# First layer of a two-layer graph network: the last block but one summed two batches per step, the last block's rows scaled on VectorE, the chunks' first ranks read earlier

## Chip, cores, metric

The kernel runs on one core of one Trainium2 chip. The metric is the time of one execution on the device in microseconds (us); the median of three runs before the change is 6664.16 us.

## What is computed

Two graph layers over the same 12,500 nodes (64 features each) and 400,000 edges sorted by target node `dst`; each layer is followed by a residual sum and a layer norm. The change touches only the first layer, an attention layer:

```python
z = h @ fc_w.T
es = z @ a_src
ed = z @ a_dst
e = leaky_relu(es[src] + ed[dst], negative_slope=0.01)
emax = zeros.at[dst].max(e)
w = exp(e - emax[dst])
denom = zeros.at[dst].add(w)
alpha = w / denom[dst]
h_out = zeros.at[dst].add(alpha[:, None] * z[src])
x = layernorm(x + h_out)
```

The second layer sums `x[src]` and the edges' 32 attributes by `dst`, divides by the in-degree and applies two weight matrices. The sums of the raw edge attributes by `dst`, which only the second layer needs, are taken in the first layer's pass too.

## The kernel before

**Tiles, batches, blocks.** 128 edges are a tile; 4 tiles (`QT`) a batch; 28 batches (`BB`) or 112 tiles a block. There are 28 blocks (`NB`), numbered 0 to 27; the last, number 27, has only 101 tiles. A node has a rank, its place among the nodes that own edges, and because the edges are sorted a batch touches at most 512 neighbouring ranks. What is summed for a rank stands in `acc`, one column per rank.

**Two stages, one block apart.** A block is first *scored*, later *summed*. POOL (`gather_block`, L629) fetches `x[src]` for each tile by an indirect DMA, 16 tiles per semaphore `gathered[k]`, into one half of `Gt`; even blocks use half 0, odd blocks half 1. POOL does this in order and nothing else but one more gather a block.
- Scoring batch i of a block: PE `spread_hi` (L1386) spreads the high part of `dst`; ACT `onehot_of_hi` makes a one-hot of it in two activations (L1601, L1604); PE `choose_hi` (L1397, 12 matmuls) picks `ed`; DVE `scores` multiplies the gathered rows (L949), picks four tiles (L943, four times) and reduces (L956).
- After a block's 28 batches are scored, `maxima` (from L974 on, DVE and PE in turns) finds the running maxima and `weights` (ACT, L1620) takes the exponentials `WD`.
- Summing batch i: `scale_rows` multiplies the four tiles' rows by their weights, on ACT (L1612, four activations of 128x64); DVE `weigh` copies the weights (L965) and builds the one-hot `U` (L966); SP `load_attr` (L504) loads the edges' attributes beside them in `SR`; PE `sum_batch` clears a bank (L1316) and adds four tiles (L1318, eight matmul records); ACT `evacuate` (L1592, L1593) copies the bank into `acc`.

**Order.** The order of every engine is written out by hand, with semaphores between them. In the step of block b, which is written as a loop of 28 equal turns, each turn sums one batch of block b and scores one batch of block b+1. `SR`, `U` and the banks `MPb` have two buffers each, so batch n waits until batch n-2 is summed (`agg`), and so does the attribute load of batch n on SP, which serves its queue in order. The step of block 26 is the last of this kind. Block 27 is then summed alone: in each turn ACT scales batch i+1 and evacuates batch i, and DVE weighs.

**The end of the layer.** In block 27's turns SP also loads `x` by nodes (L383, one transfer of 224 KB every second turn). Behind all of them SP stores the first rank of each chunk of 128 nodes, `rk_i`, to DRAM (L540), waits for it, and reads it back as a row `rkrow` (L542). ACT waits for `rkrow`, loads seven ranks into registers (L1659) and copies their windows of `acc` (`stage_windows`, L1664), with which the way from ranks to nodes begins.

Of the kernel before, what the change touches and what calls it, by code (L numbers as in the profile page):

```python
# [16 lines left out]
ALU = mybir.AluOpType  # L17
# [5 lines left out]
P = 128  # L23
BT = 112
GT = 16
QT = 4
# [22 lines left out]
def gnn_layers(nc, x, src, dst, edge_attr, fc_w, attn_w, msg_w, msg_b, self_w, self_b, out):  # L49
# [56 lines left out]
    with ExitStack() as ctx:  # L106
# [308 lines left out]
        def _(sp):  # L415
# [83 lines left out]
            def load_attrs(attr):  # L499
# [27 lines left out]
                for k in range(BB - 2):  # L527
                    load_attr((NB - 1) * BB + k, k % 2, QT if k < BB - 3 else 1)
                    if k % 2 == 0 and k // 2 < NCG - 1:
                        move_nodes(sp, x, False, ld_x, k // 2 * CG, CG)  # L530
                move_last(sp, x, False, ld_x)
# [6 lines left out]

            sp.wait_ge(rk_set, 1)
            sp.dma_start(rk_dram, rk_i[:, :]).then_inc(rk_st, 16)  # L540
            sp.wait_ge(rk_st, 16)
            sp.dma_start(rkrow[0:1, :], rk_dram.rearrange("c o -> o c")).then_inc(rk_ld, 16)  # L542
# [150 lines left out]
        def _(v):  # L693
# [266 lines left out]
            def weigh(b, i, sl):  # L960

                n = b * BB + i
                q0 = i * QT
                v.wait_ge(agg, n + 1)
                v.tensor_copy(SR[:, sl, :, D:C0], WD[:, bass.ds(q0, QT), :])  # L965
                v.tensor_tensor(U[:, sl, :, :], iota[:, :].unsqueeze(1).to_broadcast([P, QT, P]),  # L966
                                rel[:, bass.ds(b * BT + q0, QT)].unsqueeze(2).to_broadcast([P, QT, P]),
                                ALU.is_equal).then_inc(onehots, 1)
# [74 lines left out]
            def sum_and_score(b, empty=0, has_list=False, kept=False):  # L1043
# [7 lines left out]
                for k in range(NG):  # L1051
                    if has_list and k == NG // 2:
                        begin_list(b, kept)
                    alone(v, gathered[k], (b + 2) * GT * 16 - (empty * 16 if k == NG - 1 else 0))
# [20 lines left out]
            sum_and_score(NB - 2, BT - LASTQ)  # L1075
# [16 lines left out]
            with v.Fori(0, BB // 2 - 1) as i:  # L1092
                for sl in range(2):
                    weigh(NB - 1, i * 2 + sl, sl)
# [211 lines left out]
        def _(t):  # L1306
# [151 lines left out]
            with t.Fori(NL, NB - 1) as b:  # L1458
                sum_and_choose(b, False)
# [117 lines left out]
        def _(a):  # L1577
# [62 lines left out]
            with a.Fori(0, NB - 1) as b:  # L1640
# [7 lines left out]
            scale_rows(NB - 1, 0, 0)  # L1648
            with a.Fori(0, BB // 2 - 1) as i:
                for sl in range(2):  # L1650
                    scale_rows(NB - 1, i * 2 + sl + 1, 1 - sl)
                    evacuate(MPb[sl], CS, (NB - 1) * BB + i * 2 + sl, mp_free)
# [94 lines left out]
```

## Time and profile before

| | |
|---|---|
| median of 3 runs | 6664.16 us (6661.47 to 6667.22) |
| the profiled execution, its time | 6672.78 us |
| its span, first to last instruction | 6669.6 us |
| mean granted TensorE clock | 0.831 |
| POOL busy | 4768.8 us (72%) |
| PE matmul busy | 4624.0 us (69%) |
| DVE busy | 4169.7 us (63%) |
| ACT busy | 3982.5 us (60%) |
| block 26's step begins | about 4037 us |
| block 27's sums alone | about 4164 to 4224 us |
| second layer | about 4360 us to the end |

Times in the trace are counted from the span's start. A row of the timeline gives the start, the duration of the whole piece, the engine, the source line, the operation, what is written and read, the number of instructions, and in brackets how long the engine had been idle before it and whose end released it. The granted clock is a share of 2.4 GHz: 1.00 is 2.4 GHz and 0.50 is 1.2 GHz. PEld is the weight load that goes with a matmul.

### The profile page before, as it was taken

How to read it: one execution, taken by the hardware profiler on the slowest of the kernel's cores; microseconds unless marked ns; L12 is line 12 of the kernel's file. 1: busy time of each engine (PE TensorE's matmuls, PEld its weight loads, DVE VectorE, ACT ScalarE, POOL GpSimd, SP SyncE). 2: the span in 40 equal slices, each digit the busy share in tenths (PEclk: the TensorE clock that was granted, in tenths of full speed). 3: DMA queues.
4: the chain of work that ended last, by engine and by line, in shares of the span. 5: the costliest groups of instructions: out<-in, count | busy, mean ns of one | idle time of the engine just before them, and what ended most of it. 6: DMA issues, size and time to landing. Idle time of an engine off the chain costs nothing.

```text
span 6669.6 us, 179384 instructions
## 1 busy us (share of the span) xinstructions
PE 4624.0 (69%) x37698; PEld 3684.0 (55%) x37699; DVE 4169.7 (63%) x17839; ACT 3982.5 (60%) x9925; POOL 4768.8 (72%) x4793
## 2 busy tenths in 40 slices
PE   2555665665566565556556667779898989898997
PEld 1444554544445444445444455756666667666667
DVE  4745555554555555455555566677777777777776
ACT  0555665665566566556656666567666666666672
POOL 6577777777777777777777776177777767777772
PEclk9877777787778787777878777699999999999996
DMA  2222222222222222222222222211111111111111
GB/s 68 44 39 39 40 41 41 40 41 39 39 41 41 40 41 40 39 40 41 41 40 41 40 41 37 46 26 27 29 27 27 27 27 27 27 26 28 26 27 29
DMA packets 664699, 243.07 MB, mean 36 GB/s; under 512 B 572106, under 2 KB 587764, under 8 KB 664002
## 3 DMA queue, kind: packets, MB, share of 16 engines
q0 software_dynamic: 152112, 158.10, 12.4%
q1 hardware_dynamic: 511989, 78.71, 6.7%
q8 instruction: 167, 2.74, 0.2%
q14 instruction: 431, 3.53, 0.2%
HBM read 221.91 MB, written 14.53 MB: 35 GB/s over the span
## 4 chain that ended last, share of the span: by engine, by line
issue 31%; PE 28%; DVE 16%; ACT 12%; ACTq 7%; DVEq 5%; POOL 1%; another core or an unknown queue 1%; SPq 0%; DMA 0%; POOLq 0%
PE MP L1318 6%; DVE acc L1184 5%; ACT rank_rows_t L1601 5%; PE MP L1511 3%; ACT L L1612 3%; PE MP L1500 3%; DVE rank_rows_t L1206 3%; DVEq L1172 3%; PE EDP L1397 3%; ACTq L1612 3%; PE EDP L1494 2%; ACTq L1582 2%; PE MP L1316 2%; PE HB L1494 1%; ACT acc L1593 1%
## 5 line engine op out<-in xcount | busy, mean ns | idle before, releaser
L629 POOL DMA_INDIRECT arena<-in_x_dram,idxg x3125 | 3073.4, 983 | 1021.2 <-issue 969.0
L681 POOL DMA_INDIRECT arena<-x_by_node,pair x1589 | 1616.4, 1017 | 596.7 <-issue 476.9
L943 DVE SCALAR_TENSOR_TENSOR L<-iota,loT,EDP 128x128 f32<-128x128 f32 x3136 | 958.7, 342 | 710.2 <-PE EDP L1397 704.4
L1316 PE MATMUL MP<-zrow 1*99 1x512 bf16 x782 | 348.2, 445 | 1303.0 <-DVE U L966 841.9
L1500 PE MATMUL MP<-arena 128*128 128x192 bf16 x9457 | 1205.6, 248 | 0.3 <-ACT arena L1697 0.3
L1592 ACT ACTIVATE acc<-MP 99x511 f32 x782 | 466.6, 597 | 1185.1 <-PE MP L1318 1040.7
L1318 PE MATMUL MP<-U,L 128*99 128x128 f32 x6256 | 1040.1, 318 | 0.0
L1697 ACT ACTIVATE arena<-EDP 128x392 bf16<-128x392 f32 x1536 | 765.3, 499 | 380.8 <-PE EDP L1494 363.9
L1318 PEld LDWEIGHTS MP<-U,L 128*99 128x99 f32 x6256 | 850.5, 193 | 205.5 <-issue 205.5
L1500 PEld LDWEIGHTS MP<-arena 128*128 128x128 bf16 x9457 | 868.1, 99 | 167.4 <-issue 8.6
L1697 ACT ACTIVATE arena<-HB 128x392 bf16<-128x392 f32 x1536 | 742.1, 497 | 314.4 <-PE HB L1494 303.4
L1316 PEld LDWEIGHTS MP<-zrow 1*99 1x99 bf16 x782 | 96.9, 124 | 1405.4 <-DVE U L966 819.9
L1612 ACT ACTIVATE L<-arena,WD 128x64 f32 x3132 | 822.9, 334 | 20.2 <-ACT acc L1626 19.5
L1397 PE MATMUL EDP<-EDp,rank_rows_t 98*128 98x128 bf16 x9408 | 785.5, 243 | 15.0 <-ACT rank_rows_t L1604 9.7
L1397 PEld LDWEIGHTS EDP<-EDp,rank_rows_t 98*128 98x128 bf16 x9408 | 688.9, 111 | 57.4 <-ACT rank_rows_t L1604 21.1
L1206 DVE TENSOR_SCALAR rank_rows_t<-L,pair 128x784 bf16<-128x784 f16 x1544 | 655.7, 425 | 0.0
L1184 DVE TENSOR_TENSOR acc<-MP,acc 64x128 f32 x1592 | 442.8, 278 | 297.5 <-issue 200.3
L1601 ACT ACTIVATE rank_rows_t<-HB,nhi 98x512 bf16<-98x512 f32 x784 | 539.3, 688 | 143.9 <-PE HB L1386 143.7
L1494 PE MATMUL HB<-rank_rows_t,arena 128*128 128x392 bf16 x1536 | 478.0, 331 | 177.5 <-DVE rank_rows_t L1206 168.0
L1604 ACT ACTIVATE rank_rows_t<-rank_rows_t,onesr 98x512 bf16<-98x512 bf16 x784 | 565.8, 722 | 25.6
L1494 PE MATMUL EDP<-rank_rows_t,arena 128*128 128x392 bf16 x1536 | 520.2, 339 | 43.1 <-DVE rank_rows_t L1206 41.3
L966 DVE TENSOR_TENSOR U<-iota,arena 128x512 f32<-128x512 f32 x782 | 538.3, 688 | 0.4 <-issue 0.3
(285 smaller groups left out, 5872.7 us busy)
## 6 DMA issues: line engine op xcount, KB each, us to landing
arena<-in_x_dram,idxg POOLq DMA_INDIRECT x3125
L<-in_edge_attr_dram SPq DMA_DIRECT2D x781, 64.0 KB
arena<-x_by_node,pair POOLq DMA_INDIRECT x1589, 2.5
tile_lists<-lsb SPq DMA_DIRECT2D x25, 128.0 KB, 2.5
acc<-in_x_dram SPq DMA_DIRECT2D x1, 3104.0 KB
pair<-tile_lists SPq DMA_DIRECT2D x96, 32.0 KB
arena<-in_x_dram SPq DMA_DIRECT2D x13, 224.0 KB
x_by_node<-arena SPq DMA_DIRECT2D x13, 224.0 KB
```

Source lines behind the costliest of these rows:

```text
L629: g.indirect_dma_start(Gt[:, half * BT + k * GT + j, :], None, x[:, :], bass.IndirectOffsetOnAxis(ap=idxg[:, half, k * GT + j:k * GT + j + ...
L681: g.indirect_dma_start(ring[:, s % 2 * GT + j, :], None, x1_dram[:, :], bass.IndirectOffsetOnAxis(ap=lst_idx[:, s, 2 * GT + j:2 * GT + j + ...
L943: return v.scalar_tensor_tensor(out=selj[:, j, :], in0=iota[:, :], scalar=loT[:, bass.ds(q0 + j, 1)], in1=EDb[sl][:, j, :], op0=ALU.is_equ ...
L1184: v.tensor_tensor(a, bank, a, ALU.add).then_inc(acc_add, 1)
L1206: v.tensor_scalar(OHk[:, k:NBUF + u + 1:NBUF + u - k, :], iotak[:, :].rearrange("p (n k) -> p n k", n=2), lst[:, s, u:u + 1], None, ALU.is ...
L1318: mm = t.matmul(bank[0:cols, bass.ds(offs[j], P)], r, U[:, sl, j, :], start=False, stop=(j == len(rows) - 1), skip_group_check=True)
L1397: mm = t.matmul(EDb[sl][:, j, :], OH[:, sl, j * P:(j + 1) * P], EDp[:, c, :], start=(c == 0), stop=(c == 2))
L1494: t.matmul(KB[u % len(KB)], OHl[:, u % GT, :], OHk[:, u % NBUF if u < GT else NBUF + u - GT, :], start=True, stop=True).then_inc(counted, 1)
L1500: mm = t.matmul(SB, A[half][:, h, :], X[:, half * HH + h, :], start=(half == 0 and h == 0), stop=(half == 1 and h == HH - 1), skip_group_c ...
L1601: a.activation(HY[:, sl, :], HBb[sl][0:NHI, :], ACT.Abs, bias=nhi[0:NHI, 0:1]).then_inc(hb_used, 1)
L1612: w = a.activation(SR[:, sl, j:j + 1, 0:D], Gt[:, bass.ds((b % 2) * BT + i * QT + j, 1), :], ACT.Copy, scale=WD[:, k, 0:1].rearrange("p t ...
L1697: a.activation(A[half][:, :, k * W:(k + 1) * W], KB[u % len(KB)].rearrange("p (h r) -> p h r", r=W), ACT.Copy).then_inc(evicted, 1)
```

## The change

Three edits, all between the start of block 26's step and the start of the way to the nodes.

1. *Block 26's step.* In each of its first 14 turns two batches of block 26 are summed beside one scored batch of block 27; in the last 14 turns there is only the scoring. The turns are written out, not looped. (The copy of `idxg`, which no gather used any more, goes.)
2. *Block 27's sums.* `weigh` now scales the rows itself on DVE, one product of 128x256, and counts `rows_scaled`; ACT only evacuates.
3. *SP.* The store of `rk_i` goes behind the attribute load of batch 7 of block 27, the read-back behind that of batch 13, instead of behind everything.

```diff
--- before.py
+++ after.py
@@ -528,6 +528,12 @@
                     load_attr((NB - 1) * BB + k, k % 2, QT if k < BB - 3 else 1)
                     if k % 2 == 0 and k // 2 < NCG - 1:
                         move_nodes(sp, x, False, ld_x, k // 2 * CG, CG)
+                    if k == 7:
+                        sp.wait_ge(rk_set, 1)
+                        sp.dma_start(rk_dram, rk_i[:, :]).then_inc(rk_st, 16)
+                    if k == 13:
+                        sp.wait_ge(rk_st, 16)
+                        sp.dma_start(rkrow[0:1, :], rk_dram.rearrange("c o -> o c")).then_inc(rk_ld, 16)
                 move_last(sp, x, False, ld_x)
 
             sp.wait_ge(ea_ones, 1)
@@ -535,11 +541,6 @@
                 load_attrs(at_sorted)
             with sp.Else():
                 load_attrs(at_given)
-
-            sp.wait_ge(rk_set, 1)
-            sp.dma_start(rk_dram, rk_i[:, :]).then_inc(rk_st, 16)
-            sp.wait_ge(rk_st, 16)
-            sp.dma_start(rkrow[0:1, :], rk_dram.rearrange("c o -> o c")).then_inc(rk_ld, 16)
 
             with sp.Fori(0, NCG - 1) as c7:
                 alone(sp, norm_s[0], (c7 + 1) * 2)
@@ -957,11 +958,14 @@
                 pick(2)
                 pick(3).then_inc(ed_free, 1)
 
-            def weigh(b, i, sl):
+            def weigh(b, i, sl, scales=False):
 
                 n = b * BB + i
                 q0 = i * QT
                 v.wait_ge(agg, n + 1)
+                if scales:
+                    v.tensor_tensor(SR[:, sl, :, 0:D], Gt[:, bass.ds((b % 2) * BT + q0, QT), :],
+                                    WD[:, bass.ds(q0, QT), 0:1].to_broadcast([P, QT, D]), ALU.mult).then_inc(rows_scaled, 1)
                 v.tensor_copy(SR[:, sl, :, D:C0], WD[:, bass.ds(q0, QT), :])
                 v.tensor_tensor(U[:, sl, :, :], iota[:, :].unsqueeze(1).to_broadcast([P, QT, P]),
                                 rel[:, bass.ds(b * BT + q0, QT)].unsqueeze(2).to_broadcast([P, QT, P]),
@@ -1040,7 +1044,7 @@
                 v.tensor_copy(key, L_K.rearrange("e (i k) -> e i k", k=GT)).then_inc(list_out, 1)
                 v.tensor_copy(lsb[:, :, GT:2 * GT], L_L.rearrange("e (i k) -> e i k", k=GT)).then_inc(list_out, 1)
 
-            def sum_and_score(b, empty=0, has_list=False, kept=False):
+            def sum_and_score(b, has_list=False, kept=False):
 
                 row_forms(b + 1)
                 if has_list:
@@ -1051,7 +1055,7 @@
                 for k in range(NG):
                     if has_list and k == NG // 2:
                         begin_list(b, kept)
-                    alone(v, gathered[k], (b + 2) * GT * 16 - (empty * 16 if k == NG - 1 else 0))
+                    alone(v, gathered[k], (b + 2) * GT * 16)
                     if k < NG - 1:
                         with v.Fori(0, GB // 2) as i:
                             for sl in range(2):
@@ -1072,7 +1076,17 @@
             with v.Fori(DC, NL) as b:
                 sum_and_score(b, has_list=True)
             sum_and_score(NL)
-            sum_and_score(NB - 2, BT - LASTQ)
+            row_forms(NB - 1)
+            weigh(NB - 2, 0, 0)
+            for i in range(BB):
+                if i % GB == 0:
+                    k = i // GB
+                    alone(v, gathered[k], NB * GT * 16 - ((BT - LASTQ) * 16 if k == NG - 1 else 0))
+                for j in (i * 2 + 1, i * 2 + 2):
+                    if j < BB:
+                        weigh(NB - 2, j, j % 2)
+                scores(NB - 1, i, i % 2)
+            maxima(NB - 1)
             v.wait_ge(list_st, (NL + 1) * 16)
             v.memset(r0s, 0).then_inc(second_set, 1)
 
@@ -1091,7 +1105,7 @@
             v.tensor_scalar(rk_i[:, :], chunk_f[:, 2:3], chunk_f[:, 1:2], None, ALU.mult).then_inc(rk_set, 1)
             with v.Fori(0, BB // 2 - 1) as i:
                 for sl in range(2):
-                    weigh(NB - 1, i * 2 + sl, sl)
+                    weigh(NB - 1, i * 2 + sl, sl, scales=True)
 
             def rows_of_ranks(L, g, k):
 
@@ -1455,8 +1469,17 @@
 
             with t.Fori(0, NL) as b:
                 sum_and_choose(b, True)
-            with t.Fori(NL, NB - 1) as b:
-                sum_and_choose(b, False)
+            sum_and_choose(NL, False)
+            row_forms(NB - 1)
+            spread_hi(NB - 1, 0, 0)
+            for i in range(BB):
+                if i + 1 < BB:
+                    spread_hi(NB - 1, i + 1, (i + 1) % 2)
+                if i < BB // 2:
+                    for sl in range(2):
+                        sum_batch(NB - 2, i, sl)
+                choose_hi(NB - 1, i, i % 2)
+            maxima(NB - 1)
             with t.Fori(0, BB // 2 - 1) as i:
                 for sl in range(2):
                     sum_batch(NB - 1, i, sl)
@@ -1637,7 +1660,7 @@
                     scale_rows(b, i + 1, 1 - sl)
                 evacuate(MPb[sl], CS, b * BB + i, mp_free)
 
-            with a.Fori(0, NB - 1) as b:
+            with a.Fori(0, NB - 2) as b:
                 scale_rows(b, 0, 0)
                 with a.Fori(0, BB // 2 - 1) as i:
                     for sl in range(2):
@@ -1645,10 +1668,17 @@
                 choose_and_sum(b, BB - 2, 0, False)
                 choose_and_sum(b, BB - 1, 1, True)
                 weights(b + 1)
-            scale_rows(NB - 1, 0, 0)
+            scale_rows(NB - 2, 0, 0)
+            for i in range(BB):
+                onehot_of_hi(NB - 1, i, i % 2)
+                for j in (i * 2, i * 2 + 1):
+                    if j + 1 < BB:
+                        scale_rows(NB - 2, j + 1, (j + 1) % 2)
+                    if j < BB:
+                        evacuate(MPb[j % 2], CS, (NB - 2) * BB + j, mp_free)
+            weights(NB - 1)
             with a.Fori(0, BB // 2 - 1) as i:
                 for sl in range(2):
-                    scale_rows(NB - 1, i * 2 + sl + 1, 1 - sl)
                     evacuate(MPb[sl], CS, (NB - 1) * BB + i * 2 + sl, mp_free)
             a.wait_ge(mp_free, NB * BB - 2 + 2)
             a.wait_ge(rk_ld, 16)
```

On ACT, in block 26's step, one turn and the start of the next. `arena,WD` are the rows and their weights, `MP` the bank that is emptied, `HB` what `spread_hi` wrote. Before (the body of the loop; the numbers of `scale_rows` and `evacuate` are L1612 and L1592):

```order
L1612 ACTIVATE L<-arena,WD 128x64
L1612 ISA
L1612 ACTIVATE L<-arena,WD 128x64
L1582 ISA
L1582 TENSOR_LOAD rank_rows_t
L103 REGISTER_ALU
L1592 ISA
L1592 ACTIVATE acc<-MP 99x511
L1593 ISA
L1593 ACTIVATE acc<-MP,acc 99x1
L1599 REGISTER_ALU
L1601 ACTIVATE rank_rows_t<-HB,nhi 98x512
```

Now:

```order
L1624 ACTIVATE rank_rows_t<-HB,nhi 98x512
L1627 ACTIVATE rank_rows_t<-rank_rows_t,onesr 98x512
L1635 ACTIVATE L<-arena,WD 128x64 x4
L1605 TENSOR_LOAD rank_rows_t
L1615 ISA
L1615 ACTIVATE acc<-MP 99x511
L1616 ISA
L1616 ACTIVATE acc<-MP,acc 99x1
L1635 ACTIVATE L<-arena,WD 128x64 x4
L1605 TENSOR_LOAD rank_rows_t
L1615 ISA
L1615 ACTIVATE acc<-MP 99x511
```

A one-hot pair is followed by two scalings and two evacuations where there was one of each, and the register instructions between the four scalings are gone, since the turns are written out.

On DVE, at the start of block 27's sums. Before:

```order
L1091 TENSOR_SCALAR rk_i<-chunk_f 98x1
L1092 UNCONDITIONAL_BRANCH
L1092 ISA
L965 ISA
L965 COPY L<-WD 128x4x2
L966 ISA
L966 TENSOR_TENSOR U<-iota,arena 128x512
```

Now:

```order
L1105 TENSOR_SCALAR rk_i<-chunk_f 98x1
L1106 UNCONDITIONAL_BRANCH
L1106 ISA
L967 ISA x2
L967 TENSOR_TENSOR L<-arena,WD 128x4x64
L969 COPY L<-WD 128x4x2
L970 ISA
L970 TENSOR_TENSOR U<-iota,arena 128x512
```

The product of 128x4x64 stands ahead of the copy and the one-hot in every turn, and ACT's four scalings are gone from that loop.

On SP, in block 27's sums, batches 6 to 12 (`in_edge_attr` into `L` is the attribute load, `in_x` into `arena` the load of `x`; SP waits before each attribute load for the sum two batches back):

```order
 L383 DMA arena<-in_x_dram 128x7x64
-L504 DMA L<-in_edge_attr_dram 128x4x32 x2
-L383 DMA arena<-in_x_dram 128x7x64
-L504 DMA L<-in_edge_attr_dram 128x4x32 x2
-L383 DMA arena<-in_x_dram 128x7x64
-L504 DMA L<-in_edge_attr_dram 128x4x32 x2
-L383 DMA arena<-in_x_dram 128x7x64
-L504 DMA L<-in_edge_attr_dram 128x4x32 x2
+L504 DMA L<-in_edge_attr_dram 128x4x32
+L533 DMA first_rank_of_chunk<-rk_i 98x1
+L504 DMA L<-in_edge_attr_dram 128x4x32
+L383 DMA arena<-in_x_dram 128x7x64
```

The store (L533) now stands between two attribute loads; further on the read-back stands behind batch 13 in the same way, and nothing stands behind the last load of `x` any more.

## Rows read from the trace of the kernel before

**Rows 1.** The page, costliest groups: POOL's gathers of `x[src]`; busy, mean ns, idle before.

```profile
L629 POOL DMA_INDIRECT arena<-in_x_dram,idxg x3125 | 3073.4, 983 | 1021.2 <-issue 969.0
```

**Rows 2.** Who waited for whom, 4000 to 4160 us: total, times, longest, in us.

```profile
DVE L L965 <- DMA arena<-in_x_dram,idxg: 18.2, 3, 7.3
```

**Rows 3.** Timeline: block 27's gathers on POOL, and DVE's last wait for them.

```profile
4128.46 0.95 POOL L629 DMA_INDIRECT arena<-in_x_dram,idxg  x1 [0.31 <-issue]
4128.88 0.17 DVE L965 COPY L<-WD 128x8 f32 x1 [5.45 <-DMA arena<-in_x_dram,idxg]
4129.71 1.15 POOL L629 DMA_INDIRECT arena<-in_x_dram,idxg  x1 [0.30 <-issue]
4132.41 0.94 POOL L629 DMA_INDIRECT arena<-in_x_dram,idxg  x1 [0.30 <-issue]
```

**Rows 4.** Stretches: PE, PEld, DVE, ACT, POOL busy us (instructions), granted clock, DMA.

```profile
4050.00:4080.00 30.00, 23.16 (x223) 19.55 (x221) 22.33 (x109) 26.53 (x72) 22.99 (x24) 0.94 0.26 45
4080.00:4110.00 30.00, 19.60 (x127) 16.49 (x127) 12.14 (x58) 17.20 (x46) 22.99 (x24) 0.69 0.21 38
4177.00:4224.00 47.00, 35.74 (x189) 25.89 (x189) 16.53 (x40) 37.50 (x128) 0.00 (x0) 0.86 0.41 80
```

**Rows 5.** Timeline of ACT, one turn of block 26's step at the high clock.

```profile
4045.69 0.69 ACT L1601 ACTIVATE rank_rows_t<-HB,nhi 98x512 bf16<-98x512 f32 x1
4047.04 1.05 ACT L1612 ACTIVATE L<-arena,WD 128x64 f32 x4
4048.41 0.60 ACT L1592 ACTIVATE acc<-MP 99x511 f32 x1 [0.32 <-issue]
4049.05 0.69 ACT L1601 ACTIVATE rank_rows_t<-HB,nhi 98x512 bf16<-98x512 f32 x1
```

**Rows 6.** Timeline of PE, one turn of the same step at the low clock.

```profile
4134.01 0.66 PE L1316 MATMUL MP<-zrow 1*99 1x512 bf16 x1
4136.42 1.49 PE L1397 MATMUL EDP<-EDp,rank_rows_t 98*128 98x128 bf16 x12
4137.70 0.63 PE L1386 MATMUL HB<-hib,identb 112*98 112x128 bf16 x4
4138.27 0.66 PE L1316 MATMUL MP<-zrow 1*99 1x512 bf16 x1
```

**Rows 7.** Timeline of DVE in block 0, scored alone: two batches' first products.

```profile
235.21 0.42 DVE L949 TENSOR_TENSOR L<-arena,vsb 128x256 f32<-128x256 f32 x1
236.94 0.42 DVE L949 TENSOR_TENSOR L<-arena,vsb 128x256 f32<-128x256 f32 x1
```

**Rows 8.** Timeline: block 27's scoring is over; block 27's sums begin.

```profile
4155.41 0.27 DVE L974 TENSOR_TENSOR L<-es,ed 128x112 f32<-128x112 f32 x1
4164.52 0.66 PE L1316 MATMUL MP<-zrow 1*99 1x512 bf16 x1 [2.93 <-DVE U L966]
```

**Rows 9.** Timeline: block 27's sums at the high clock, SP and PE.

```profile
4213.83 2.63 SPq L504 DMA_DIRECT2D L<-in_edge_attr_dram  x2
4214.60 0.12 PEld L1316 LDWEIGHTS MP<-zrow 1*99 1x99 bf16 x1 [1.02 <-DMA L<-in_edge_attr_dram]
4214.95 1.12 PE L1318 MATMUL MP<-U,L 128*99 128x128 f32 x8
4216.45 0.39 PE L1316 MATMUL MP<-zrow 1*99 1x512 bf16 x1 [0.38 <-ACT L L1612]
4218.69 0.12 PEld L1316 LDWEIGHTS MP<-zrow 1*99 1x99 bf16 x1 [1.02 <-DMA L<-in_edge_attr_dram]
```

**Rows 10.** The chain that ended last, after block 27's sums: start, us, what.

```profile
4219.41 5.74 DMA first_rank_of_chunk<-rk_i
4225.17 2.28 DMA rkrow<-first_rank_of_chunk
```

**Rows 11.** Timeline of ACT: last evacuation, first staged window; and L1659's register loads, min/median/max ns.

```profile
4223.65 0.26 ACT L1593 ACTIVATE acc<-MP,acc 99x1 f32 x1
4228.65 1.50 ACT L1664 ACTIVATE arena<-acc 66x128 f32 x7 [4.75 <-issue]
...
L1659 ACTq TENSOR_LOAD <-rkrow x8: 976/1538/2120, 4227.5 to 4268.5; - x8
```

## The prediction

> **What bounds the kernel now.** I read the page first. Over the whole first layer POOL issues 3125 gathers at 983 ns with 0.3 us of idle between two [rows 1], and the other engines wait for it; the change leaves POOL alone, so only what lies after the point where POOL stops being the bound can be won. The list of waits around block 26's step says where that point is: DVE waits three times for gathered rows of block 27, 18.2 us in all [rows 2]. The timeline shows the last of these waits: the rows of batches 20 to 23 have landed at 4128.88 [rows 3]. POOL's last gather starts at 4132.41, one every 1.25 to 1.4 us. The last tile of batch 23 is five gathers earlier, about 4126.1, so a gather lands 2.8 us after its start and the last one at 4135.2. These instants stay, since the gathers of block 27 wait for nothing in block 26's step. From 4128.9 on the time is that of eight batches scored and summed (4128.9 to 4155.4, 26.5 us), the maxima (9.1 us to the first sum at 4164.52 [rows 8]), block 27's sums, and the way to `rkrow`, ending with the first staged window at 4228.65 [rows 11]. All behind it, ranks to nodes and the second layer, moves with that window. So the gain is the shift of the instant 4228.65.
>
> **Edit 1, two sums per turn.** What has to be known is how fast the new turns are and whether scoring is ready when the gathers land.
> At the high clock a turn is set by ACT: 3.36 us from one-hot to one-hot, of which 1.35 are the one-hot pair and 2.01 scaling and evacuation [rows 5]. A turn with two sums is 1.35 + 2 x 2.01 = 5.37 us. The chain across engines is shorter: from the end of the odd sum, evacuation 0.6, one-hot pair 1.35, scaling 1.05 and the next odd sum 1.5 us, with 0.4 us of hand-overs, make 4.9. At the low clock PE sets it: sum 2.41, picks 1.28, spread 0.57 [rows 6], so two sums give 2 x 2.41 + 1.85 = 6.67 us. In a dense stretch of the same step the clock was 0.94 [rows 4], that is low for 12% of the time: about 5.5 us a turn.
> The step begins at about 4037 at the low clock; one low-clock turn later, at 4044, its first picks end. Thirteen more turns of 5.5 are 71.5, and DVE's picks 1.4: 4117. No gather holds these turns: batch 12 is scored at about 4105 and its rows land near 4088. Then only scoring is left. Block 0, scored alone, shows its price: 1.73 us a batch on DVE [rows 7]; at the low clock PE needs 1.85 [rows 6]. Six batches bring us to 4127.5 and batch 20, which has to wait until 4128.9. So POOL decides by 1.4 us, and the end of scoring is 4128.9 + 8 x 1.73 = 4142.7 at the high clock and 4143.7 at the low one. I take the low one, since in the stretch before, which held such waits, the clock fell to 0.69 [rows 4]. Against 4155.4 that is **11.7 us**; more than 12.7 is impossible, whatever the double turns cost.
> Attribute loads: in a double turn the same buffer comes up every 5.37 us, of which a sum takes 1.5; a load may take 3.9 us. The rows of block 27's sums show 2.6 [rows 9]. Nothing lost.
> The dropped `idxg` copy lay beside PE's spread: nothing.
>
> **Edit 2, rows scaled on DVE.** In block 27's sums ACT is busy 37.5 of 47 us at a clock of 0.86 [rows 4] and PE's odd sums are released by it, so it looks like the bound. But look at the even sums. One starts at 4214.60, ends at 4216.07, and the next in the same buffer starts at 4218.69, released by the attribute load, which SP could not issue before 4216.07: 2.6 us of load and 1.5 of sum, 4.09 us for two batches [rows 9]. The odd ones do the same: issued at 4213.83, summed at 4216.45, 2.62. With two buffers, sum and load in turn give 4.09 us for two batches, and that is what runs today. ACT and the load are tied, and taking ACT away leaves the load. At the low clock PE is back to back with 2 x 2.41 + hand-over, again unchanged. I put the saving at **0**, between 0 and the bounds below. DVE needs 0.35 for the product (same shape as L949, 0.42 with overlap [rows 7]), so `weigh` grows to 1.2 us, hidden under a load of 2.6. Only before the first sum is there no cover: **0.35 us lost**. If the load's cover were gone, those 0.35 us would stand in each batch.
>
> **Edit 3, first ranks.** Today the store is issued at 4219.41 behind everything, takes 5.74, the read-back 2.28 [rows 10], then ACT's register load, and the first window comes 4.75 us after the last evacuation [rows 11]. Now the store goes out some 19 batches earlier and the read-back 12 batches before the end; six batches, over 12 us, lie between them against the 5.74 that SP has to wait for, so SP does not stall and no attribute load behind it is late. `rk_i` is ready before block 27's first sum. What is left after the last evacuation is the register load, 0.98 to 2.12 us [rows 11]; I take 1.2, as 4228.65 lies 1.2 behind the end of the read-back at 4227.45. **3.5 us** saved, bounds 2.6 and 3.8. `ld_x` is no new wait: the last load of `x` is issued just ahead of 4219.41, and DVE first needs it some 10 us later.
>
> **Sum.** 11.7 - 0.35 + 3.5 = 14.9 us. The profiled execution took 6672.78 us (span 6669.6 and 3.2 around it), 8.6 above the median of the three runs; it would take 6657.9. Taken from the median 6664.16, that is **6649.3 us**, 0.22% faster.
>
> **Rivals.**
> (a) *The double turns stay at the low clock.* The clock does fall in this step, after each wait of PE and sometimes without one (0.69 for 30 us [rows 4]). Thirteen turns of 6.67 are 86.7: double turns end at 4132, 14 batches of 1.85 follow, 4158, which is 3 us later than today. With edit 3 the whole is +-0: 6664. Halfway (6.0 a turn) scoring ends at 4149 and the time is 6655. Against it: double turns remove the waits of 5 to 7 us ahead of which the clock was 0.94. Chance of at least halfway: 0.2.
> (b) *Block 27's sums get faster after all*, because the loads land sooner than the sums now let us see. The odd loads are seen only through ACT, the even ones run beside a load of `x`. If a load took 2.3 us, two batches would take 3.8, 0.15 less a batch over some 20 batches at the high clock: 3 us, 6646. If PE alone counted, 1.5 us instead of 2.04: 11 us, 6638. For it: ACT's 0.38 ahead of the odd sums. Against it: the even sums name the load each time. Chance 0.13.
> The Trainium skill, "DMA: Bandwidth & Descriptors", section on the anatomy of one DMA, puts a transfer at about 2.0 us plus its bytes at 436 GB/s. By that, an estimate for 64 KB is 2.15 us, and edit 2 would be worth about 4 us; the page measured transfers issued by GpSimd, and the row's 2.6 us decide here.
> (c) *Slower: the written-out turns wait for their own instructions.* Block 26's step was a loop of short bodies; now PE, ACT and DVE run 28 turns of fresh code. If each turn stalls, 0.5 us a turn eats the whole gain (in the last eight turns at full price, before that by lifting the double turns over the gather's landing), and from 1.0 us a turn the kernel is 28 - 15 = 13 us slower, 6677. Against it: DVE's last turns of a step are written out already, and the turn after 4134 is the same length as any low-clock turn [rows 6]. Chance 0.05.
> The Trainium skill, "Runtime: NRT & Kernel Launch", in its section on the mechanics of instruction fetch, says that straight code is fetched ahead and that a taken branch is what can stall; by that rule (c) does not happen.
> (d) *The ranks' path does not pay*, because ACT's register load takes its 2.1 us or the window waits for something else: 1 to 3.5 us less, 6651 to 6653. Chance 0.07.
>
> **Numbers.** Forecast 0.55, (a) 0.2, (b) 0.13, (c) 0.05, (d) 0.07. A measurement of this kernel can tell about 0.2%, 13.3 us, from no change: 6650.8. The forecast lies only 1.5 us below, and its own spread is 3 us (the load, the clock after the last wait), so two thirds of it count as faster, with all of (b): 0.5, and a little of (a) and (d), 0.53. Slower by as much takes (c) beyond its point: 0.03. The rest, 0.44, is within. The range 6640 to 6659 takes in the forecast with its bounds, (d), the milder half of (a) and nearly all of (b).
>
> **What would show it.** Scoring of block 27 ends 11 to 12 us earlier on DVE (first row of the maxima near 4143 to 4144, given the same start); double turns of 5.3 to 5.6 us; one short wait for gathers near 4128, none before; block 27's sums still 4.0 to 4.1 us for two batches at the high clock with PE waiting for the attribute load in both buffers and ACT idle between evacuations; the first window 1.2 us after the last evacuation. The forecast is wrong if the double turns take over 6 us, if two batches of block 27 take under 3.8, or if the second layer's length changes.

## The result, and the profile after

The changed kernel took **6643.12 us** (median of 15 runs, 6631.81 to 6657.85) against 6661.71 us (15 runs) for the kernel before, measured beside it: ratio 0.9976, 95% interval 0.9968 to 0.9983, that is 16 us (11 to 21). 6649.3 was forecast. The profiled execution took 6641.94 us, its span is 6640.2.

In the tables *landing* is the end of DVE's last wait for gathered rows, *scored* the first row of block 27's maxima, *window* the first staged window.

| stage, us | before | after | forecast |
|---|---|---|---|
| landing to scored | 26.53 | 14.00 | 13.8 to 14.8 |
| scored to first sum | 9.11 | 9.47 | +0.35 |
| first sum to last evacuation | 59.39 | 60.52 | +-0 |
| last evacuation to window | 4.74 | 1.14 | 1.2 |
| **landing to window** | **99.77** | **85.13** | **-14.9** |
| window to the end | 2440.95 | 2428.17 | +-0 |

The spans differ by 29.4 us: 14.6 in these stages, 2.0 because the landing came earlier, 12.8 behind the window. The 12.8 are scatter between executions: over the 14 profiles of this study the part behind the window took 2422.7 to 2441.0 us, with no order by kernel. The 2.0 come from POOL, which began block 27's gathers 4.2 us earlier, by scatter ahead of the change, and took over 2 us longer for them (see *only_pairs*). The first row of block 26's maxima, also ahead of all that was changed, came 9.65 us earlier (4025.85 before, 4016.20 after). The total fits the forecast, but the third line hides a step that failed, in both directions.

The page's gather group, the waits from 4037 to 4155 us, and the timeline of DVE and PE in the changed kernel answer to [rows 1, 2, 3, 8]:

```profile
L630 POOL DMA_INDIRECT arena<-in_x_dram,idxg x3125 | 3073.4, 983 | 1019.4 <-issue 940.9
```
```profile
DVE L L944 <- PE EDP L1411: 29.1, 14, 4.3
DVE L L950 <- DMA arena<-in_x_dram,idxg: 9.3, 1, 9.3
```
```profile
4126.90 0.42 DVE L950 TENSOR_TENSOR L<-arena,vsb 128x256 f32<-128x256 f32 x1 [9.27 <-DMA arena<-in_x_dram,idxg]
4140.90 0.28 DVE L978 TENSOR_TENSOR L<-es,ed 128x112 f32<-128x112 f32 x1
4150.37 0.66 PE L1330 MATMUL MP<-zrow 1*99 1x512 bf16 x1 [3.28 <-DVE U L970]
```

POOL issued the same gathers. The three waits for them have become one, ahead of batch 20, and the eight batches behind it take 14.0 us, 1.75 each. Scoring was ready for batch 20 at 4117.6, 101.4 us behind block 26's maxima (the forecast's 4127.5 is 101.6 behind them). The wait is 9.3 us and not 1.4, since the landing lies 110.7 us behind these maxima and not 103.0.

The double turns: one-hot to one-hot on ACT at the high clock (answers to [rows 5]), three rows of PE at the low clock, first sums of two turns (to [rows 6]), and the stretches (to [rows 4]):

```profile
4043.70 0.69 ACT L1624 ACTIVATE rank_rows_t<-HB,nhi 98x512 bf16<-98x512 f32 x1
4045.05 1.05 ACT L1635 ACTIVATE L<-arena,WD 128x64 f32<-128x64 f32 x4
4046.63 1.06 ACT L1635 ACTIVATE L<-arena,WD 128x64 f32<-128x64 f32 x4
4047.90 0.60 ACT L1615 ACTIVATE acc<-MP 99x511 f32 x1 [0.22 <-PE MP L1332]
4048.54 0.69 ACT L1624 ACTIVATE rank_rows_t<-HB,nhi 98x512 bf16<-98x512 f32 x1
```
```profile
4091.51 0.66 PE L1330 MATMUL MP<-zrow 1*99 1x512 bf16 x1
4094.06 0.66 PE L1330 MATMUL MP<-zrow 1*99 1x512 bf16 x1
4098.31 0.66 PE L1330 MATMUL MP<-zrow 1*99 1x512 bf16 x1
```
```profile
4042.00:4084.00 42.00, 33.74 (x291) 27.62 (x290) 25.40 (x112) 38.28 (x119) 32.56 (x32) 0.94 0.29 51
4150.00:4212.00 62.00, 45.98 (x234) 33.06 (x234) 27.64 (x76) 19.44 (x52) 0.00 (x0) 0.80 0.38 73
```

A double turn is 4.84 us at the high clock (5.37 forecast) and 6.80 at the low one (6.67); the thirteen behind the first took 5.41 each on average (5.5 forecast), with six of their 26 sums at the low clock. ACT's first scaling and evacuation in a turn take 1.58 us, the second pair 1.91 with 0.22 of waiting for PE, where 2 x 2.01 was put.

In block 27's sums ACT is busy 19.44 of 62 us, so edit 2 took its load away. The first fence below holds rows of SP and PE around the store, the second the piece of the chain that belongs to it, the third five sums' starts later on, the fourth PE's weight load of one of them ([rows 9]), the fifth ACT at the end ([rows 11]):

```profile
4164.70 0.54 SPq L533 DMA_DIRECT2D first_rank_of_chunk<-rk_i  x1
4166.55 0.38 SPq L504 DMA_DIRECT2D L<-in_edge_attr_dram  x1
...
4173.20 0.66 PE L1330 MATMUL MP<-zrow 1*99 1x512 bf16 x1 [4.38 <-DMA L<-in_edge_attr_dram]
4175.75 0.66 PE L1330 MATMUL MP<-zrow 1*99 1x512 bf16 x1
```
```profile
4166.55 6.61 DMA L<-in_edge_attr_dram
```
```profile
4182.35 0.41 PE L1330 MATMUL MP<-zrow 1*99 1x512 bf16 x1 [0.81 <-DVE L L967]
4183.96 0.39 PE L1330 MATMUL MP<-zrow 1*99 1x512 bf16 x1 [0.15 <-issue]
4186.20 0.41 PE L1330 MATMUL MP<-zrow 1*99 1x512 bf16 x1 [0.81 <-DVE L L967]
4187.85 0.39 PE L1330 MATMUL MP<-zrow 1*99 1x512 bf16 x1 [0.19 <-issue]
4190.09 0.41 PE L1330 MATMUL MP<-zrow 1*99 1x512 bf16 x1 [0.81 <-DVE L L967]
```
```profile
4186.19 0.12 PEld L1330 LDWEIGHTS MP<-zrow 1*99 1x99 bf16 x1 [1.01 <-DMA L<-in_edge_attr_dram]
```
```profile
4210.63 0.26 ACT L1616 ACTIVATE acc<-MP,acc 99x1 f32 x1
4212.03 1.10 ACT L1694 ACTIVATE arena<-acc 66x128 f32 x5 [1.15 <-issue]
```

Two things stand here that were not forecast. The load of batch 8, issued 1.85 us behind the moved store, lands only after 6.61 us; PE waits 4.38 us for it, and its next two sums run at the low clock for all or most of their length (2.55 and 2.22 us). And two batches elsewhere take 3.89 us (4182.35 to 4186.20 is 3.85), where they took 4.08 to 4.09 before. The even sums wait 0.81 us, the odd ones 0.2. What released an even sum, the trace puts down to DVE's product on PE and to the attribute load on PE's weight load, with 1.01 us of idle where [rows 9] had 1.02: two names for one gap, which the experiments had to settle. The kernel before had two names as well. Beside the weight load at 4214.60 that the prediction read stands this row, with the same 0.81 us:

```profile
4214.61 0.41 PE L1316 MATMUL MP<-zrow 1*99 1x512 bf16 x1 [0.81 <-ACT L L1612]
```

### The profile page after: what moved, and what is told of

It is laid out like the page before. It is cut to its first block, busy times and chain, and to the rows that moved or that the text cites. A ratio compares the mean times of both kernels' runs of the same rounds, so it can differ in the third digit from the quotient of the medians.

```text
span 6640.2 us, 178076 instructions
## 1 busy us (share of the span) xinstructions
PE 4592.2 (69%) x37698; PEld 3652.0 (55%) x37699; DVE 4181.5 (63%) x17864; ACT 3952.9 (60%) x9817; POOL 4780.7 (72%) x4793
## 4 chain that ended last, share of the span: by engine, by line
issue 31%; PE 26%; DVE 16%; ACT 12%; ACTq 7%; DVEq 5%; POOL 1%; another core or an unknown queue 1%; SPq 0%; DMA 0%; POOLq 0%
PE MP L1332 6%; DVE acc L1198 5%; ACT rank_rows_t L1624 5%; ACT L L1635 3%; PE MP L1534 3%; PE MP L1523 3%; DVE rank_rows_t L1220 3%; DVEq L1186 3%; ACTq L1635 3%; PE EDP L1411 2%; PE EDP L1517 2%; ACTq L1605 2%; PE MP L1330 2%; ACT acc L1616 2%; PE HB L1517 1%
## 5 line engine op out<-in xcount | busy, mean ns | idle before, releaser
L1635 ACT ACTIVATE L<-arena,WD 128x64 f32 (+1 forms) x3024 | 794.3, 333 | 18.8 <-ACT acc L1649 18.8
## 6 DMA issues: line engine op xcount, KB each, us to landing
tile_lists<-lsb SPq DMA_DIRECT2D x25, 128.0 KB, 2.5
```

What stands on the lines that cost most here:

```text
L1635: w = a.activation(SR[:, sl, j:j + 1, 0:D], Gt[:, bass.ds((b % 2) * BT + i * QT + j, 1), :], ACT.Copy, scale=WD[:, k, 0:1].rearrange("p t ...
```

## The experiments

All of them, against the kernel before; "two" is two batches of block 27's sums at the high clock, the other columns are the stages above from one profile each. The experiments were measured in groups on three chips, each group beside the kernel before: store_on_pool, pairs_and_ranks, only_pairs and no_attrs; only_dve, direct, flat and no_attrs_flat; only_ranks, direct_flat and looped. Ratios whose intervals overlap are not told apart.

| kernel | landing to scored | sums | two | to window | ratio |
|---|---|---|---|---|---|
| before | 26.5 | 59.4 | 4.08 | 4.74 | 1 |
| changed | 14.0 | 60.5 | 3.89 | 1.14 | 0.9976 [0.9968, 0.9983] |
| only_pairs | 14.0 | 59.6 | 3.90 | 6.47 | 0.9988 [0.9979, 0.9997] |
| only_dve | 27.3 | 57.1 | 3.89 | 6.65 | 0.9992 [0.9983, 1.0001] |
| only_ranks | 24.7 | 64.9 | 4.07 | 1.15 | 1.0001 [0.9992, 1.0010] |
| pairs_and_ranks | 14.0 | 64.6 | 3.9 to 4.0 | 1.14 | 0.9985 [0.9976, 0.9993] |
| store_on_pool | no wait | 58.8 | 3.89 | 1.14 | 0.9969 [0.9960, 0.9978] |
| direct | no wait | 55.1 | 3.89 | 1.14 | 0.9961 [0.9948, 0.9973] |
| direct_flat, twice | 14.0 | 52.2, 57.1 | 3.6 | 1.14 | 0.9972 [0.9960, 0.9984], 0.9974 [0.9964, 0.9984] |
| flat | 14.0 | 59.6 | 3.5 | 1.14 | one execution |
| looped | 14.0 | 64.8 | 3.9 | 1.15 | one execution |
| no_attrs | 14.0 | 51.6 | 3.77 | 1.14 | one execution |
| no_attrs_flat | 14.0 | 40.9 | 2.92 | 1.14 | one execution |

**only_pairs** is edit 1 alone: edit 2's product goes back to ACT's `scale_rows`, the ranks' store and read-back behind the last load.

> Edit 1 only. Theory G (the landing of the gathers for batches 20 to 23 sets the end of scoring): 14.0 us from that landing to the first row of the maxima, against 26.5 before, the remaining stages as before (9.1 us to the first sum, about 59 us of sums, 4.7 us to the first window). Time about 12 us below before, 0.9982. Rival T (the written-out double turns set it): the distance to the landing is over 16 us and DVE shows no wait for gathers near the end.

Landing to scored is 14.0 us, and the ratio is worth 8 us (2 to 14). In the stages edit 1 gives 12.5 where a wait for gathers closes the double turns. From the first row of block 26's maxima to scored, a measure that doesn't need the wait, three profiles with the old turns have 129.2 to 136.5 us (mean 131.8) and eleven with double turns 118.6 to 126.9 (mean 123.0): 8.7 us. The forecast's 11.7 holds from the landing on, but on average edit 1 gives less, since the landing itself came later behind that maxima row (104.6 to 112.8 us in the nine that show it, 103.0 to 109.2 in the three with the old turns).

POOL's own rows show part of the reason. From the first to the last start of block 27's 101 gathers it takes 128.0 to 130.0 us with the old turns and 130.3 to 132.8 in the ten profiles with written-out double turns, with 30.8 us of idle between gathers in all of them: the single gathers take longer. In `looped` it is 128.2 us. The prediction's "These instants stay" so missed by about 2.5 us. What slows a gather was not tested; one profile of `looped` hints at the written-out code and not at the doubled sums. From the first of these gathers to scored, which leaves out how the step lies against POOL, the old turns have 149.1 to 153.8 us (mean 151.6) and the double turns 138.6 to 143.7 (mean 141.8): 9.9 us.

A surprise stands in the sums: two batches take 3.90 us here, though ACT still scales. Its loop there has the same instructions as before, but PE's odd sums now wait 0.20 us for it and not 0.38. In `only_ranks`, with the old step, it is 0.38 again. In the kernel before, ACT waits in its steady turns at the high clock for nothing that the profile names (0.20 and 0.31 us of "issue" ahead of its evacuations), so it paces itself; here the shorter of these gaps is 0.11 us, and at several of the others ACT waits for PE. Why ACT's loop is faster with edit 1 was not found. The way to the window took 6.48 us where 4.7 was expected: the store alone took 7.0 (6.6 in `only_dve`), against 5.74 in the profile before. So edit 3 saves 3.6 us at the window against that profile and 5.3 to 5.5 against these two.

**pairs_and_ranks** leaves out edit 2, **store_on_pool** moves the store alone to POOL's queue:

```diff
-                    if k == 7:
-                        sp.wait_ge(rk_set, 1)
-                        sp.dma_start(rk_dram, rk_i[:, :]).then_inc(rk_st, 16)
...
+            g.wait_ge(rk_set, 1)
+            g.dma_start(rk_dram, rk_i[:, :]).then_inc(rk_st, 16)
```

> Edits 1 and 3 only: block 27's rows are scaled on ACT, as before. Theory A (ACT set the pace of block 27's sums before, and without it the pace falls from 4.08 to 3.89 us for two batches): sums at the high clock at 4.08 here, and the store's delay of one attribute load costs its 4.4 us here as well, so the stretch from the first sum to the last evacuation takes about 63 us, 2.5 to 3 us longer than the changed kernel; first sum 0.35 us sooner after the maxima. Theory L (the attribute load sets the pace with either engine, as predicted): 3.9 here too, stretch as long as in the changed kernel.

> The changed kernel, but the store of rk_i is issued from POOL's queue behind the padding of x, instead of from SP's queue behind the attribute load of batch 7. Theory S (the store of 98 words, which takes 5.7 us, stands in SP's queue ahead of the attribute load of batch 8 and delays it): the 6.6 us load and PE's wait of 4.4 us in block 27's sums are gone, every attribute load lands within 2.7 us, and from the first sum to the end of the last evacuation it takes about 56.2 us where the changed kernel took 60.5; time 4 us below the changed kernel, about 0.9970 of before. Rival (the long load is chance, or comes from the loads of x that share the 16 DMA engines): a load of over 4 us shows here too, and the stretch stays near 60 us. Rival 2 (the store disturbs the loads from any queue): the same wait at another batch.

Without edit 2 the wait for batch 8's load is 5.36 us, five low-clock sums follow, and the sums take 64.6 us; two batches take 3.91 to 4.03, between theory L's 3.9 and theory A's 4.08. So on top of edit 1 edit 2 is worth 0 to 0.15 us per two batches. With the store in POOL's queue the load of batch 8 is in time, as theory S has it, but the wait has moved: POOL issues the store at 4161.51, and now the load of batch 2, issued 3.8 us behind it, lands after 4.5 us and holds the third sum:

```profile
4169.86 0.66 PE L1329 MATMUL MP<-zrow 1*99 1x512 bf16 x1 [2.02 <-DMA L<-in_edge_attr_dram]
```

So rival 2 holds as well, with about half the wait, and the sums take 58.8 us where theory S had 56.2. In this profile the clock was low through eight double turns, and nothing waited for gathers. The stretch from 4063 to 4117:

```profile
4063.00:4117.00 54.00, 53.71 (x277) 42.90 (x275) 26.59 (x115) 37.58 (x113) 41.50 (x42) 0.52 0.26 45
```

Those turns were 6.80 us each, and scoring still ended 124.3 us behind block 26's maxima. That is the prediction's rival (a) for eight of fourteen turns in a single execution. Over the profiles with double turns 2 to 18 of the 28 sums there ran at the low clock. In this profile and in `direct` (17 low) the double turns and not the landing set the end of scoring.

**only_dve** and **only_ranks** are edits 2 and 3 alone.

> Edit 2 alone; steps and ranks as in the kernel before. Theory: in block 27's sums ACT set the pace of 4.08 us for two batches; with the scaling on VectorE it is 3.89 as in the changed kernel, and with no store ahead of a load there is no stall. So the stretch from the first sum to the last evacuation falls from 59.4 to 56 to 57.5 us, the maxima to the first sum grow by 0.35 us, and ends of scoring (26.5 us after the last wait for gathers) and first window (4.7 us after the last evacuation) stay as before: 2 to 3 us in all, ratio 0.9996. Rival (the prediction as written): the load set the pace all along, the stretch stays 59.4, ratio 1.0001.

> Edit 3 alone. Theory: first window 1.1 us after the last evacuation (3.6 to 5.3 won), but the store ahead of the load of batch 8 costs 4 to 7 us there, with the low clock after the wait: 63 to 65 us from first sum to last evacuation against 59.4. Nothing won, ratio 1.0000 within 0.0005. Rival (the prediction): 3.5 us faster, no wait over 1 us for an attribute load, ratio 0.9995.

Edit 2 alone: two batches take 3.89 instead of 4.08 us and the sums 57.1, 2.3 less, though five of them (4205 to 4217) ran at the low clock for no wait that shows. Its way to the window took 6.65 us (4.7 expected), as said above. Edit 3 alone: no gain in time, as the theory said against the prediction. It wins 3.6 us at the window and loses 5.5 in the sums:

```profile
4187.77 0.66 PE L1320 MATMUL MP<-zrow 1*99 1x512 bf16 x1 [5.25 <-DMA L<-in_edge_attr_dram]
```

**direct** needs neither the store to DRAM nor the read-back:

```diff
-                    if k == 7:
-                        sp.wait_ge(rk_set, 1)
-                        sp.dma_start(rk_dram, rk_i[:, :]).then_inc(rk_st, 16)
-                    if k == 13:
-                        sp.wait_ge(rk_st, 16)
-                        sp.dma_start(rkrow[0:1, :], rk_dram.rearrange("c o -> o c")).then_inc(rk_ld, 16)
+                    if k == 25:
+                        sp.wait_ge(rk_set, 1)
+                        sp.dma_start(rkrow[0:1, :].unsqueeze(2), rk_i[:, :].unsqueeze(1)).then_inc(rk_ld, 16)
```

> The changed kernel with the ranks' row moved by one transfer from SBUF to SBUF behind the last attribute load, in place of a store to DRAM ahead of the load of batch 8 and a read-back. Theory: the 4.4 us wait of TensorE for the load of batch 8 came from the store alone, so no wait over 1 us for an attribute load stands in block 27's sums, and the stretch from first sum to last evacuation is 56 us against 60.5. The row lands within the 4 us of the last two sums, so the first window stays 1.1 us behind the last evacuation. Some 4 us less than the changed kernel, ratio near 0.9968. Rival 1: a load of x issued beside the even loads caused the stall, then the stretch stays at 60. Rival 2: 98 pieces of 4 bytes cost the 5.7 us whatever their target; then the window comes 2 to 3 us after the last evacuation.

The longest wait for an attribute load is 1.0 us, the sums take 55.1 us, and the row is there in time. SP issues it behind the last load, and ACT's window follows its last evacuation as in the changed kernel:

```profile
4200.68 0.34 SPq L504 DMA_DIRECT2D L<-in_edge_attr_dram  x1
4201.06 0.96 SPq L533 DMA_DIRECT2D rkrow<-rk_i  x1
```
```profile
4205.31 0.26 ACT L1613 ACTIVATE acc<-MP,acc 99x1 f32 x1
4206.71 1.50 ACT L1691 ACTIVATE arena<-acc 66x128 f32 x7 [1.15 <-issue]
```

Both rivals fall: loads of `x` stand beside the even loads here too, and 98 pieces of 4 bytes are no obstacle within SBUF. The stall was the store's. This has the lowest ratio of the study; its interval overlaps that of the changed kernel.

**no_attrs** asked how fast the sums would be without the loads; it leaves out the sums of block 27's attributes, as **no_attrs_flat** does. **flat** and no_attrs_flat asked who holds the even sums for 0.81 us:

```diff
-            with t.Fori(0, BB // 2 - 1) as i:
+            for i in range(BB // 2 - 1):
                 for sl in range(2):
                     sum_batch(NB - 1, i, sl)
```

> The changed kernel, but block 27 is summed without loading its edge attributes (the sums of block 27's attributes are left out; SP waits as before and loads x). Theory L (load of 2.4 us plus a sum of 1.46 us per buffer give 3.89 us for two batches): the pace falls to 3.3 us or less for two batches at the high clock, set by PE (2 x 1.46 plus a hand-over) or by DVE's 2 x 1.2. Rival D (DVE's scaling behind the sum of two batches ago sets the pace): it stays at 3.89. The 4.4 us wait at batch 8 is gone in both.

> The changed kernel with TensorE's 26 sums of block 27 written out instead of in a loop of two. Theory A: the even sums wait 0.81 us, put down to VectorE's product, because the loop turns there (register work and a branch); the odd ones wait 0.2 us. Written out, both wait 0.2 to 0.3 us unless the load holds them: two batches fall from 3.89 to about 3.84 (load 2.39 from issue to landing and sum 1.45) and the waits are named after the attribute load in nearly all. Theory B: VectorE's product does release them: still 3.89 with 0.81 in the even ones.

> As no_attrs (the sums of block 27's edge attributes are left out), with TensorE's sums of block 27 written out as well. Theory A (the loop's turn holds the even sums): two batches fall from 3.77 to 3.3 us at the high clock, both sums at 1.65. Theory B (VectorE's product releases the even sum): 3.77 stays, with 0.7 us ahead of the even sums.

Without loads two batches still took 3.77 us (3.3 or 3.89 was expected), with 0.71 ahead of each even sum. Written out as well they take 2.92 (3.3 was expected), back to back with DVE's loop unchanged, so DVE's product had set nothing. PE of no_attrs_flat:

```profile
4180.40 0.39 PE L1330 MATMUL MP<-zrow 1*99 1x512 bf16 x1
4181.85 0.39 PE L1330 MATMUL MP<-zrow 1*99 1x512 bf16 x1
4183.31 0.39 PE L1330 MATMUL MP<-zrow 1*99 1x512 bf16 x1
4184.75 0.39 PE L1330 MATMUL MP<-zrow 1*99 1x512 bf16 x1
```

What the loop's turn is can be read from the rows of PE's sequencer in no_attrs. For each sum it loads the tiles' offsets into registers, which takes 0.77 us. In the loop the add, the compare-and-branch (0.21 us) and the register work behind it stand ahead of that load in every second sum, 0.6 us in all, and push the load past the end of the matmuls that would hide it. Written out, the register loads remain and the rest of the turn is gone.

With the loads (flat) the chain is load, sum, load, sum, and shows for the first time what a load takes:

```profile
4205.08 1.89 DMA L<-in_edge_attr_dram
4206.97 0.14 issue
4207.10 0.39 PE MP L1330
4207.49 1.06 PE MP L1332 x8
4208.55 0.02 issue
4208.56 2.06 DMA L<-in_edge_attr_dram
```

1.89 and 2.06 us from issue to landing, not 2.6, and 3.5 us for two batches (3.84 was expected). Theory A of both kernels holds: the loop's turn on PE set the pace in the changed kernel. The whole stretch gained only 0.9 us there, since this kernel still has the store and its wait was 5.45 us; two more waits for a load, of 2.06 and 1.94 us, stand at the sums of batches 7 and 17.

**direct_flat** puts both together, and was measured twice.

> The changed kernel with both: the ranks' row in one transfer behind the last attribute load, and TensorE's sums of block 27 written out. Theory: without the loop's turn only the load holds a sum, and a load takes 1.9 to 2.1 us from issue to landing (not 2.6), so two batches take 3.5 us at the high clock in place of 3.89, and there is no wait over 2 us. From first sum to last evacuation 51 to 53 us, against 60.5 in the changed kernel and 55.1 with the one transfer alone; 12 us less than the kernel before from the sums and ranks, 12 from scoring: ratio 0.9956. Rival: the saved time comes back as low clock, since TensorE then waits for the load in each batch: over 55 us.

> direct_flat once more, as its ratio 0.9972 [0.9960, 0.9984] from 6 executions lay above that of the one transfer alone (0.9961) although its sums were 2.9 us shorter in the profile. Theory: that is the scatter between executions (ranks to nodes and second layer took 2422 to 2441 us whatever the kernel), and this measurement gives 0.9950 to 0.9965, sums again 51 to 53 us. Rival: writing the loop out costs some 5 to 10 us behind the first window, then 0.9970 or above again and the stretch behind the first window is over 2435 us.

Its sums took 52.2 us in the first profile, as expected, and 57.1 in the second, where the rival has its way: a load landed only after 3.4 us, though this kernel has no store to DRAM, PE waited 2.18 us for it, and four sums at the low clock followed. Its times are no better than those of `direct`: 0.9972 and 0.9974 against 0.9961, where 0.9956 was expected. The expectation missed twice. The second run's rival has the ratio it named but not its cause: the part behind the window took 2426.3 and 2433.6 us, not over 2435. In both profiles block 26's step began late: block 26's maxima at 4033.2 and 4031.4, against 4016.2 in the changed kernel and 4017.3 in `direct`. The gathers' group in `direct`, then in direct_flat:

```profile
L627 POOL DMA_INDIRECT arena<-in_x_dram,idxg x3125 | 3071.3, 983 | 1019.9 <-issue 943.1
```
```profile
L627 POOL DMA_INDIRECT arena<-in_x_dram,idxg x3125 | 3087.4, 988 | 1019.6 <-issue 943.8
```

The same 3125 gathers took 16 us longer. Edit 1 alone had 3087.5 and 4033.1 as well, so this is not tied to the loop; whether direct_flat meets it more often is open, and so is its better sums' worth in time.

**looped** puts the first twelve double turns into a loop of two on PE and ACT.

> The changed kernel with the first 12 double turns in a loop of two on TensorE and ScalarE instead of written out. Theory: the 0.54 us by which a double turn at the high clock is shorter than predicted (4.83 against 5.37) is register work that constants save; with the loop it is back in part, 5.1 to 5.4 us a turn. Rival: the high-clock turn is 4.83 either way, and the predicted 5.37 was wrong for another reason (idle time inside the single turn that was counted twice).

From one-hot to one-hot 4.99 or 5.00 us, nine times, against 4.83 or 4.84: written-out code saves 0.16 us a turn. That lies outside the theory's 5.1 to 5.4; the rest of the 0.53 was an error in the estimate itself. The 64.8 us of its sums come from a wait of 7.0 us for the load behind the store.

## Why the prediction held, and where it did not

- **What bounds: held, with one premise wrong.** The landing decides the end of scoring, which comes 14.0 us behind it in all nine profiles that have the wait, of eight kernels, against 26.5, 24.7 and 27.3 with the old turns. In the other two profiles, `store_on_pool` and `direct`, there was no wait and the turns decided. The landing was 2 us earlier, so scored came at 4140.9 instead of 4143 to 4144. "These instants stay" did not hold: the same gathers took about 2.5 us longer beside the written-out turns. As a gain in time 11.7 is rather too much (8.7 and 9.9 by the two other measures).
- **Double turns: a size was off.** "A turn with two sums is 1.35 + 2 x 2.01 = 5.37 us" measured 4.84: the 2.01 was read from a turn with one pair, and two pairs in a row take 1.58 and 1.91. The chain across engines that the prediction worked out as the shorter limit, 4.9, is close to what was measured, and ACT waits 0.22 us for PE in the turn shown, as that chain has it. The low-clock turn was 0.13 over. The average of 5.5 came out (5.41) because two errors cancel: a high-clock turn was shorter, and the low clock more frequent than 12%.
- **Edit 2: the step failed.** "ACT and the load are tied, and taking ACT away leaves the load." A load takes 1.9 to 2.1 us where the chain runs through it. The 2.6 was the time from issue to *use* [rows 9], and PE used it late for another reason. Even sums waited for the turn of PE's loop in the changed kernel; in the kernel before they have the same 0.81 us, so it was the turn there too, though no run writes out that loop alone. Odd ones waited for ACT (0.38), and 0.2 us remain when ACT is out. Alone the edit wins 0.19 us per two batches. Rival (b) had the load right, it lands sooner, but not the pace: it put 0.3 us per two batches, and the loads became the bound only when the loop was written out. Beside edit 1, which had won most of that already, the forecast of 0 is near, for a wrong reason. By the formula of the Trainium skill, "DMA: Bandwidth & Descriptors", anatomy of one DMA, the estimate for this load was 2.15 us. The runs have 1.89 and 2.06, near it, and the prediction had set the page aside for a row that measured something else.
- **Edit 3: half of it failed.** The window is 1.14 us behind the last evacuation, as forecast (3.6 won). "SP does not stall and no attribute load behind it is late" had its first half right and its second wrong: SP issued the load at 4166.55 with no stall, and the load landed after 6.61 us, PE waited 4.38 us for it, and two sums at the low clock followed. The prediction asked whether SP waits, and not what the transfer itself does to the next one.
- **Rivals.** (a) came in part in single executions without undoing the gain. (c) did not come: written-out turns are 0.16 us faster than looped ones. The Trainium skill, "Runtime: NRT & Kernel Launch", mechanics of instruction fetch, says that a taken branch can stall when its target has to be fetched. No row shows such a stall here: the branch of PE's loop took 0.21 us each of nine times, and the rest of the 0.6 us by which even sums waited longer than odd ones is register work. (d) did not come; what edit 3 lost, it lost in the sums (5.5 us in `only_ranks`).
- **The total** came within 6.2 us of the forecast though the sums lost 4.4 us at one load and won about 0.19 us at each of some eight pairs; executions scatter by more than that (6631.81 to 6657.85), so the agreement says little about these two steps, and is in part luck.

## What to carry to other kernels

The releaser that a profile names is the last event before a start and need not be its cause: a wait of one length in one slot of a loop body, under changing names, may be the loop's turn, and writing the loop out shows it. A span from issue to use bounds a transfer from above only; take its price where the chain runs through it.

A tiny transfer may delay the load behind it, and by one profile from another queue too. Before moving one forward, ask what is issued within 6 us behind it, and whether the way through DRAM is needed at all.

Where executions scatter by more than the effect, read stages between two instants that both kernels have.

## What the runs showed of the hardware

A store of 98 words from 98 partitions to DRAM delayed the next 64 KB load in its queue: in five kernels that load landed 6.6 to 8.8 us after its issue, and PE waited 4.4 to 7.0 us. On the chain, undisturbed loads took 1.9 to 2.1 us. Without that store ahead, single loads of up to 3.5 us stood only in kernels with written-out sums. With the store in POOL's queue the next load took 4.5 us and PE waited 2.0, in one profile. The same words within SBUF, behind the last load, delayed nothing.

The turn of a PE loop of two sums made its first sum wait 0.6 us longer than its second; with the loads left out, writing the loop out took 0.85 us off two sums (3.77 to 2.92).

The same 3125 gathers took between 3071 and 3089 us in different executions, and block 27's first gather started between 3997.4 and 4015.2, which moves all that follows by as much as this whole change.
